# Streaming spectral filter, one core: tile 15 loaded in two transfers, next image's loads set among the stores, folds read from PSUM, turns in a second bank, three tiles in the pause

## The chip, the cores and the metric

The kernel runs on 1 core of one Trainium2 chip. The metric is the time of one execution on the device in microseconds (us); several executions give a median. "The trace" is one profiled execution. TensorE is PE in its rows, VectorE is DVE, ScalarE is ACT; SP is SyncE, which issues every DMA here and computes nothing.

## The reference, cut to what matters

```python
x_proj = jnp.einsum('mc,bchw->bmhw', w_in, x)          # x: (16, 256, 128, 128) -> 16 modes
fs = jnp.fft.fftshift(jnp.fft.fft2(x_proj, norm='ortho'), axes=(-2, -1))
mag_avg = jnp.abs(fs).mean(axis=1)                       # mean over the modes
energy = segment_sum(mag_avg * high_mask, bin_idx, 180)  # per image: 180 angles
...                                                      # smooth, two highest peaks, gain by angle
x_enh = jnp.fft.ifft2(jnp.fft.ifftshift(fs * gain, axes=(-2, -1)), norm='ortho').real
out = x + jnp.einsum('cm,bmhw->bchw', w_out, x_enh)
```

The output of an image needs the gain, the gain needs the energy of the whole spectrum, and so the whole image has to be read before its first output row. Each image is 16.8 MB in and 16.8 MB out, 537 MB for the 16 images.

## The kernel before, in words

A "batch" is one image. An image is 16 tiles of 8 rows; a tile is 128 channels by 2 channel blocks k by 1024 pixels, 1 MB. SBUF has 23 slots for tiles (`xs`): the 16 of an image stay there until its output is added in place, so 7 tiles (`SPARE`) of the next image fit beside them. Tile t of an image takes the slot of the tile 23 before it, that is, of tile t-7 of the image before for t of 7 and more.

Work on an image goes through these stages.

- **Streaming in.** `project(b, t)` multiplies a tile by `w_in` on PE (L386, 16 rows of a trace per tile) into PSUM bank 6, ACT copies it to SBUF (L565), `turn_tile` transposes it on PE (L397) into the other half of bank 6, and ACT copies the turned tile out (L575). Tiles 0 to 7 go into `xt` inside `image`; tiles 8 to 15 go to a small buffer `late_rows`, and DVE makes the sum and the difference of it with the mirrored rows (`fold`, L667 and L668).
- **The transform** starts when the last fold is done: L486 and L495 (two halves of the transform), magnitudes, sum over modes (L506), sums by angle (L518, L526), the choice of peaks and the gain as a chain of small DVE instructions (L726 to L776). PE is free in most of it and projects the first `AHEAD` = 2 tiles of the next image there; this stage is called the pause, since no output is made in it.
- **Back.** `back` (L535) is half of the inverse transform; four copies of 128x512 bring it from PSUM into `spectrum`, two on ACT (L634) and two on DVE (L781). They read each mode's 128 rows in a run and write them 16 elements apart (`by_mode`).
- **Streaming out.** `filter_rows` (L418) finishes 16 rows at a time in bank 7, `expand` (L437) multiplies by `w_out` into one of three buffers of two banks, and DVE adds the result to the tile in its slot (L674), 32 adds per image, each 128x1024. `ORDER` says which tile and block an add belongs to: 0 and 1 of block 0, 0 and 1 of block 1, then 2 and 3, and so on. SP stores each 512 KB when it is added (L338).

The stream of the old image and that of the new one are woven together by hand, in steps s = 0 to 16: step s expands the pairs of `EXPANDS[s]` for the old image (one pair, that is two adds, in steps 0 to 8, two pairs in steps 9 to 11, one in step 12, none later), turns tile s-1 of the new image and projects tile s. An expand has two halves, and its first waits until the add three buffers back is done. `keep_warm` (L403) is PE work with no use but to keep its clock up.

SP's program for an image is written out in `step`: 7 loads for the spare slots, 8 stores of the old image, then 3 stores before each load until `NEEDED` = 19 stores are issued, the remaining loads, the last 13 stores. A load waits until both stores of the tile that was in its slot have landed. Everything on SP is issued in this order.

## Time and profile before

| | us |
|---|---|
| median of 3 runs | 1517.73 (1515.62 to 1518.61) |
| the profiled execution | 1515.18 |
| its span, first to last instruction | 1513.2 |
| PE busy, share of the span | 1257.9, 83% |
| DVE busy | 891.0, 59% |
| ACT busy | 377.5, 25% |
| mean granted PE clock | 0.992 of full |
| HBM read and written | 270.39 MB and 268.44 MB |

Busy shares are of the whole span; the kernel repeats one pattern 15 times, and what limits it is read inside one repetition. A repetition is taken here from the start of L486 (the transform) of one image to that of the next, and "+41.0" means 41.0 us after such a start.

### The profile page before, as it was taken

How to read it: one execution, taken by the hardware profiler on the slowest of the kernel's cores; microseconds unless marked ns; L12 is line 12 of the kernel's file. 1: busy time of each engine (PE TensorE's matmuls, PEld its weight loads, DVE VectorE, ACT ScalarE, POOL GpSimd, SP SyncE). 2: the span in 40 equal slices, each digit the busy share in tenths (PEclk: the TensorE clock that was granted, in tenths of full speed). 3: DMA queues.
4: the chain of work that ended last, by engine and by line, in shares of the span. 5: the costliest groups of instructions: out<-in, count | busy, mean ns of one | idle time of the engine just before them, and what ended most of it. 6: DMA issues, size and time to landing. Idle time of an engine off the chain costs nothing.

```text
span 1513.2 us, 32870 instructions
## 1 busy us (share of the span) xinstructions
PE 1257.9 (83%) x14462; PEld 824.0 (54%) x14462; DVE 891.0 (59%) x1461; ACT 377.5 (25%) x961; POOL 0.2 (0%) x4
## 2 busy tenths in 40 slices
PE   7887888878888887888878888788888878888775
PEld 3654646555465554745546465554645546555463
DVE  0465674646647465565656746566474665656558
ACT  2322223232132322323222232321323213232220
POOL 0000000000000000000000000000000000000000
PEclk9999999999999999999999999999999999999988
DMA  9879799897989979899797998989899798997929
GB/s 363 328 287 417 298 385 395 327 416 301 408 340 378 417 293 415 334 379 414 298 413 305 380 411 305 417 305 409 351 362 416 298 415 336 376 415 284 415 115 379
DMA packets 144604, 540.95 MB, mean 357 GB/s; under 512 B 12752, under 2 KB 13136, under 8 KB 144336
## 3 DMA queue, kind: packets, MB, share of 16 engines
q1 hardware_dynamic: 144464, 538.87, 90.4%
q8 instruction: 114, 1.87, 0.5%
q14 instruction: 26, 0.21, 0.0%
HBM read 270.39 MB, written 268.44 MB: 356 GB/s over the span
## 4 chain that ended last, share of the span: by engine, by line
PE 64%; DVE 25%; ACT 4%; issue 3%; DMA 2%; SPq 2%; DVEq 0%; ACTq 0%
PE ps L437 20%; DVE x_slots L674 16%; PE ps L386 9%; PE ps L418 8%; PE ps L397 5%; PE ps L403 4%; PE ps L535 4%; PE ps L486 4%; PE ps L495 4%; PE ps L506 4%; DMA x_slots<-in_x 2%; ACT spectrum L634 2%; ACT late_rows L575 2%; SPq L332 2%; PE ps L518 1%
## 5 line engine op out<-in xcount | busy, mean ns | idle before, releaser
L674 DVE TENSOR_TENSOR x_slots<-ps,x_slots 128x1024 f32<-128x1024 f32 x512 | 602.5, 1218 | 254.5 <-PE ps L437 254.5
L437 PE MATMUL ps<-room,w_out_sb 32*128 32x256 f32 x4096 | 338.8, 418 | 127.9 <-DVE x_slots L674 127.9
L437 PEld LDWEIGHTS ps<-room,w_out_sb 32*128 32x128 f32 x4096 | 178.3, 185 | 250.2 <-issue 246.3
L386 PE MATMUL ps<-x_slots,w_in_sb 128*32 128x256 f32 x4096 | 274.4, 385 | 4.6 <-DMA x_slots<-in_x 3.9
L403 PE MATMUL ps<-mats_sb 128*128 128x256 bf16 x1358 | 192.6, 275 | 31.3 <-ACT late_rows L575 27.0
L565 ACT COPY projected<-ps 128x256 f32<-128x256 f32 x256 | 95.3, 372 | 381.4 <-PE ps L386 381.4
L403 PEld LDWEIGHTS ps<-mats_sb 128*128 128x128 bf16 x1358 | 123.0, 98 | 80.9 <-ACT late_rows L575 42.6
L386 PEld LDWEIGHTS ps<-x_slots,w_in_sb 128*32 128x32 f32 x4096 | 107.8, 109 | 103.7 <-issue 42.3
L418 PE MATMUL ps<-mats_sb,spectrum 128*128 128x128 f32 x1024 | 150.5, 290 | 14.0 <-ACT spectrum L634 11.3
L418 PEld LDWEIGHTS ps<-mats_sb,spectrum 128*128 128x128 f32 x1024 | 126.0, 194 | 56.6 <-issue 38.1
L397 PE MATMUL ps<-mats_sb,projected 128*128 128x128 f32 x512 | 112.1, 301 | 32.1 <-ACT projected L565 32.1
L667 DVE TENSOR_TENSOR image<-image,late_rows 128x128 f32<-128x128 f32 x128 | 36.7, 287 | 168.0 <-ACT late_rows L575 168.0
L582 ACT COPY room<-ps 128x256 f32<-128x256 f32 x128 | 47.7, 373 | 338.8 <-PE ps L418 338.8
L397 PEld LDWEIGHTS ps<-mats_sb,projected 128*128 128x128 f32 x512 | 51.4, 140 | 122.1 <-ACT projected L565 102.2
L696 DVE TENSOR_TENSOR image<-image 128x260 f32<-128x260 f32 x64 | 27.1, 423 | 93.8 <-ACT image L608 93.8
L535 PE MATMUL ps<-mats_sb,spectrum 128*128 128x128 f32 x512 | 63.9, 285 | 20.6 <-DVE spectrum L776 20.6
L535 PEld LDWEIGHTS ps<-mats_sb,spectrum 128*128 128x128 f32 x512 | 60.9, 198 | 25.0 <-DVE spectrum L776 18.3
L575 ACT COPY image<-ps 128x128 f32<-128x128 f32 x128 | 48.3, 378 | 96.3 <-PE ps L397 96.3
L575 ACT COPY late_rows<-ps 128x128 f32<-128x128 f32 x128 | 49.6, 388 | 86.9 <-PE ps L397 73.5
L486 PE MATMUL ps<-mats_sb,image 128*64 128x130 f32 x1024 | 60.3, 276 | 9.2 <-DVE image L668 9.2
L486 PEld LDWEIGHTS ps<-mats_sb,image 128*64 128x64 f32 x1024 | 56.4, 137 | 13.7 <-DVE image L668 13.7
L495 PE MATMUL ps<-image,mats_sb 128*128 128x260 f32 x256 | 61.1, 389 | 0.0
(54 smaller groups left out, 630.1 us busy)
## 6 DMA issues: line engine op xcount, KB each, us to landing
x_slots<-in_x SPq DMA_DIRECT2D x256, 1024.0 KB, 15.9
out<-x_slots SPq DMA_DIRECT2D x512, 512.0 KB, 10.3
bin_counts_sb<-in_bin_counts SPq DMA_DIRECT2D x1, 1150.5 KB, 18.7
mats_sb<-in_mats SPq DMA_DIRECT2D x1, 482.0 KB, 3.5
w_out_sb<-in_w_out_t SPq DMA_DIRECT2D x8, 16.0 KB, 11.5
theta_sb<-in_theta SPq DMA_DIRECT2D x1, 65.0 KB, 10.8
reach_sb<-in_reach SPq DMA_DIRECT2D x1, 65.0 KB, 11.4
w_in_sb<-in_w_in_t SPq DMA_DIRECT2D x1, 16.0 KB, 3.2
```

Source lines behind the costliest of these rows:

```text
L386: mm = nc.tensor.matmul(pj[BAND * j:BAND * j + BAND, :], w_in_sb[:, k, :], xs[:, b.slot(t), k, 2 * W * rows:2 * W * rows + 2 * W], start=( ...
L397: mm = nc.tensor.transpose(tr[:, to, :], pc[:, W * r:W * r + W], matrix["ident"])
L403: nc.tensor.matmul(ps[:, bank, 0:C], idle[:, 0:P], idle, start=True, stop=True, skip_group_check=True)
L418: mm = nc.tensor.matmul(yp[:, i, :], turned_rows[:, sine, half_block, rows, :], table, start=(sine == 0), stop=(sine == 1), skip_group_che ...
L437: mm = nc.tensor.matmul(expanded[n % 3][:, bank, columns], w_out_sb[rows, e, P * k:P * k + P], y_sb[block % 4][rows, :], start=True, stop= ...
L486: mm = nc.tensor.matmul(half[g][64 * d:64 * d + 64, m // 2, place], xt[:, MG * g + m, 64 * d:64 * d + 64], table, start=True, stop=True, t ...
L495: mm = nc.tensor.matmul(spec[g][:, c], matrix["fold"], half_done[:, MG * g:MG * g + MG, c, :], start=True, stop=True, skip_group_check=True)
L506: mm = nc.tensor.matmul(mag_sums, matrix["ident"], roots[g][:, HW_ * m:HW_ * m + HW_], start=(g == 0 and m == 0), stop=(g == GROUPS - 1 an ...
L535: mm = nc.tensor.matmul(back_h[g][:, m, :], spectrum[:, MG * g + m, 1:1 + P], matrix["back_h"], start=True, stop=True, skip_group_check=True)
L565: nc.scalar.copy(pc[:], pj).then_inc(pc_copied, 1)
L575: nc.scalar.copy(rows, src).then_inc(xt_written, 1)
L674: nc.vector.tensor_tensor(rows, expanded[n % 3], rows, ALU.add).then_inc(added, 1)
```

## The change

- `AHEAD` is 3: three tiles are projected and turned in the pause.
- The turned tiles go to bank 7 or bank 6, by a table `TURN_BANK`: to bank 6 where the same step filters rows (which are written to bank 7), else to bank 7. `late_rows` is gone: DVE folds tiles 8 to 15 straight from PSUM, and ACT no longer copies them. The fold reads and writes `xt` mode by mode, 128 elements apart.
- In a step both halves of the expand come first, then the turn, then the filtering. DVE folds between the two adds of a step.
- Most of the `WARM_BEFORE` products go; three others stand in steps 13 to 15, in bank 5.
- The back copies write rows outside and 4 modes inside: 4 elements in a run, read 128 elements apart in PSUM (`by_row`).
- Tile 15 of an image comes in two transfers, one per channel block, each with a semaphore of its own; `project` waits for the second one only after the products of the first.
- SP issues the 7 loads for the spare slots among the last stores of the image before instead of after all of them: the first one after store 23, 4 stores behind the one that frees its slot.

```diff
-AHEAD = 2
-WARM_BEFORE = {8: 16, 12: 4, 13: 4, 14: 4, 15: 4}
+AHEAD = 3
+WARM_BEFORE = {8: 16}
+FILTERED_IN = {s: ROWS_AT[e] for s, pairs in enumerate(EXPANDS) for e in pairs if e in ROWS_AT}
+TURN_BANK = [6 if t >= AHEAD and t + 1 in FILTERED_IN else 7 for t in range(TILES)]
...
+STORES_BETWEEN = 4
...
-        by_mode = turned.rearrange("p (h m) -> p m h", m=M)
+        by_row = turned.rearrange("p (h m) -> p h m", m=M)
...
-                sp.dma_start(xs[:, slot], x_tiles[b.number, t]).then_inc(x_loaded[slot], 16)
+                if t < TILES - 1:
+                    sp.dma_start(xs[:, slot], x_tiles[b.number, t]).then_inc(x_loaded[slot], 16)
+                else:
+                    for k in range(NK):
+                        sp.dma_start(xs[:, slot, k], x_tiles[b.number, t][:, k]).then_inc(last_loaded[k], 16)
...
+                spare = 0
                 if b.number > 0:
                     for n in range(issued, PAIRS):
                         store(b.before(), n)
+                        while (b.number + 1 < B and spare < SPARE
+                               and n >= ADDED[TILES - SPARE + spare, NK - 1] - 1 + STORES_BETWEEN):
+                            load(b.after(), spare)
+                            spare += 1
...
-                if t >= 1:
-
-                    pe.wait_ge(xt_written, b.at(TILES, t))
+                if t < TILES - 1:
+                    pe.wait_ge(x_loaded[b.slot(t)], b.loads(t) * 16)
+                wait_until_read(b, last_turn(6, t))
                 for k in range(NK):
+                    if t == TILES - 1:
+                        pe.wait_ge(last_loaded[k], b.at(16, 16))
...
-                    if pairs:
-                        expand(old, pairs[0], 0)
-                    if old and new and ahead <= s - 1:
-                        turn_tile(new, s - 1)
+                    for e in pairs:
+                        expand(old, e, 0)
+                        expand(old, e, 1)
+                        if e == pairs[0] and new and ahead <= s - 1:
+                            turn_tile(new, s - 1)
+                        if e in ROWS_AT:
+                            filter_rows(old, ROWS_AT[e], new, s)
+                    if old and new and not pairs:
                         turn_tile(new, s - 1)
...
+                        if old and not EXPANDS[s]:
+
+                            pe.wait_ge(added, old.at(PAIRS, PAIRS - 2))
+                            keep_warm(3)
...
-                    upper = xt[:, :, h:h + ROWS]
-                    nc.vector.tensor_tensor(xt[:, :, 64 + h:64 + h + ROWS], upper, late_rows[:], ALU.subtract)
-                    nc.vector.tensor_tensor(upper, upper, late_rows[:], ALU.add).then_inc(folded, 1)
+                    by_rows = lambda rows: rows.rearrange("p m (j r) -> p r j m", r=2)
+                    upper, lower = by_rows(xt[:, :, h:h + ROWS]), by_rows(xt[:, :, 64 + h:64 + h + ROWS])
+                    late = turns[TURN_BANK[t]].rearrange("p r (j m) -> p r j m", j=BANDS)[:, :, :, 0:M]
+                    nc.vector.tensor_tensor(lower, upper, late, ALU.subtract)
+                    nc.vector.tensor_tensor(upper, upper, late, ALU.add).then_inc(folded, 1)
...
-                    nc.vector.tensor_copy(by_mode[:, MG * g:MG * g + MG, :], back_h[g]).then_inc(v_copied, 1)
+                    nc.vector.tensor_copy(by_row[:, :, MG * g:MG * g + MG],
+                                          back_h[g].rearrange("p m n -> p n m")).then_inc(v_copied, 1)
```

What PE does in steps 1 to 3 of a stream, before. L418 is a filtering, L437 an expand (x8 both halves, x16 two whole steps), L386 a projection, L397 a turn:

```order
L418 MATMUL ps<-mats_sb,spectrum 128x128 x4
L437 MATMUL ps<-room,w_out_sb 128x256 x16
L418 MATMUL ps<-mats_sb,spectrum 128x128 x4
L386 MATMUL ps<-x_slots,w_in_sb 32x256 x8
L437 MATMUL ps<-room,w_out_sb 128x256 x4
L397 MATMUL ps<-mats_sb,projected 128x128 x2
L437 MATMUL ps<-room,w_out_sb 128x256 x4
L386 MATMUL ps<-x_slots,w_in_sb 32x256 x8
```

The same place after the change, where these are L463, L482, L421 and L439:

```order
L463 MATMUL ps<-mats_sb,spectrum 128x128 x4
L482 MATMUL ps<-room,w_out_sb 128x256 x16
L463 MATMUL ps<-mats_sb,spectrum 128x128 x4
L482 MATMUL ps<-room,w_out_sb 128x256 x8
L421 MATMUL ps<-x_slots,w_in_sb 32x256 x8
L482 MATMUL ps<-room,w_out_sb 128x256 x8
L439 MATMUL ps<-mats_sb,projected 128x128 x2
L463 MATMUL ps<-mats_sb,spectrum 128x128 x4
L421 MATMUL ps<-x_slots,w_in_sb 32x256 x8
```

Tile 2's projection and turn have left steps 2 and 3 for the pause, and a turn no longer stands between the halves of an expand.

PE from step 12 to the transform (L486), before; L403 is `keep_warm`:

```order
L437 MATMUL ps<-room,w_out_sb 128x256 x4
L403 MATMUL ps<-mats_sb 128x256 x4
L386 MATMUL ps<-x_slots,w_in_sb 32x256 x8
L397 MATMUL ps<-mats_sb,projected 128x128 x2
L403 MATMUL ps<-mats_sb 128x256 x4
L386 MATMUL ps<-x_slots,w_in_sb 32x256 x8
```

After, from the same expand on; L445 is `keep_warm`:

```order
L482 MATMUL ps<-room,w_out_sb 128x256 x8
L439 MATMUL ps<-mats_sb,projected 128x128 x2
L421 MATMUL ps<-x_slots,w_in_sb 32x256 x8
L439 MATMUL ps<-mats_sb,projected 128x128 x2
L421 MATMUL ps<-x_slots,w_in_sb 32x256 x8
L445 MATMUL ps<-mats_sb 128x256 x3
L439 MATMUL ps<-mats_sb,projected 128x128 x2
L421 MATMUL ps<-x_slots,w_in_sb 32x256 x8
```

The products that stood ahead of a projection now stand behind it, where PE waits for ACT's copy in any case.

SP's loads (L332) and stores (L338) for one image, from load 9 on, before:

```order
L332 DMA x_slots<-in_x 128x2x1024
L338 DMA out<-x_slots 128x1024 x3
L332 DMA x_slots<-in_x 128x2x1024
L338 DMA out<-x_slots 128x1024 x2
L332 DMA x_slots<-in_x 128x2x1024 x5
L338 DMA out<-x_slots 128x1024 x13
L332 DMA x_slots<-in_x 128x2x1024 x7
```

After (loads are L348, the halves of tile 15 L351, stores L357), from load 11 on:

```order
L348 DMA x_slots<-in_x 128x2x1024 x4
L351 DMA x_slots<-in_x 128x1024 x2
L357 DMA out<-x_slots 128x1024 x5
L348 DMA x_slots<-in_x 128x2x1024
L357 DMA out<-x_slots 128x1024 x3
L348 DMA x_slots<-in_x 128x2x1024
L357 DMA out<-x_slots 128x1024
L348 DMA x_slots<-in_x 128x2x1024
L357 DMA out<-x_slots 128x1024 x3
L348 DMA x_slots<-in_x 128x2x1024
L357 DMA out<-x_slots 128x1024
L348 DMA x_slots<-in_x 128x2x1024 x3
```

The 8 stores, the 3 before each load and the 2 before load 11 stand as they did; only the 13 stores and 7 loads behind load 15 are mixed.

## Rows read from the trace of the kernel before

**Rows 1.** Page, DMA queue: packets, MB, share of 16 engines' span.

```profile
q1 hardware_dynamic: 144464, 538.87, 90.4%
```

**Rows 2.** An instruction run once per image: ns min/median/max, first and last start.

```profile
L734 DVE COPY room<-ps x16: 161/161/161, 66.7 to 1449.2; 128x2 f32<-128x2 f32 x16
```

**Rows 3.** PE timeline: transform starts of two images; start us, us, ..., [idle before <-releaser].

```profile
697.33 0.89 PE L486 MATMUL ps<-mats_sb,image 128*64 128x130 f32 x12 [0.57 <-DVE image L668]
...
789.25 1.00 PE L486 MATMUL ps<-mats_sb,image 128*64 128x130 f32 x14 [0.57 <-DVE image L668]
```

**Rows 4.** Windows of that repetition: length, engines' busy us, PEclk, DMA share, GB/s.

```profile
697.30:724.00 26.70, 24.30 (x289) 19.94 (x289) 14.61 (x43) 9.96 (x24) 0.00 (x0) 1.00 0.94 377
724.00:729.00 5.00, 4.68 (x53) 3.77 (x53) 2.25 (x2) 0.74 (x2) 0.00 (x0) 1.00 0.03 11
729.00:738.30 9.30, 7.50 (x97) 4.25 (x92) 7.17 (x7) 1.71 (x5) 0.00 (x0) 1.00 0.91 360
738.30:743.30 5.00, 5.00 (x66) 2.63 (x58) 3.19 (x3) 1.28 (x4) 0.00 (x0) 1.00 0.95 267
743.30:781.60 38.30, 31.09 (x364) 17.68 (x360) 26.89 (x32) 7.80 (x21) 0.00 (x0) 1.00 1.02 407
781.60:789.30 7.70, 5.02 (x52) 2.45 (x52) 1.48 (x6) 2.02 (x6) 0.00 (x0) 1.00 1.03 420
```

**Rows 5.** SP timeline at load 7; an engine's row merges equal issues.

```profile
738.35 0.46 SPq L332 DMA_DIRECT2D x_slots<-in_x  x1
```

**Rows 6.** DMA issues at 768.2 to 768.5, load 15: KB, us from issue to landing.

```profile
x_slots<-in_x SPq DMA_DIRECT2D x1, 1024.0 KB, 13.3
```

**Rows 7.** DMA issues at 727.9 to 728.1, first store of an image.

```profile
out<-x_slots SPq DMA_DIRECT2D x1, 512.0 KB, 4.6
```

**Rows 8.** PE timeline, end of the stream (tiles 14 and 15).

```profile
783.22 1.07 PE L386 MATMUL ps<-x_slots,w_in_sb 128*32 128x256 f32 x16
...
786.25 1.07 PE L386 MATMUL ps<-x_slots,w_in_sb 128*32 128x256 f32 x16
787.81 0.44 PE L397 MATMUL ps<-mats_sb,projected 128*128 128x128 f32 x2 [0.49 <-ACT projected L565]
```

**Rows 9.** Timeline of all engines, ACT's copy of tile 15.

```profile
788.28 0.39 ACT L575 COPY late_rows<-ps 128x128 f32<-128x128 f32 x1 [0.53 <-PE ps L397]
```

**Rows 10.** PE timeline, steps 0 to 4 of the stream.

```profile
725.57 1.15 PE L437 MATMUL ps<-room,w_out_sb 32*128 32x256 f32 x16
...
730.67 1.15 PE L437 MATMUL ps<-room,w_out_sb 32*128 32x256 f32 x16 [1.40 <-DVE x_slots L674]
731.74 1.16 PE L418 MATMUL ps<-mats_sb,spectrum 128*128 128x128 f32 x8
732.83 1.07 PE L386 MATMUL ps<-x_slots,w_in_sb 128*32 128x256 f32 x16
...
734.84 0.71 PE L437 MATMUL ps<-room,w_out_sb 32*128 32x256 f32 x8
...
736.96 0.71 PE L437 MATMUL ps<-room,w_out_sb 32*128 32x256 f32 x8 [0.40 <-DVE x_slots L674]
```

**Rows 11.** Groups by line: busy us, mean ns | idle before, releaser.

```profile
L690 DVE COPY spectrum<-ps 128x260 f32<-128x260 f32 x128 | 47.0, 419 | 0.0
...
L603 ACT COPY image<-ps 128x520 f32<-128x520 f32 x64 | 37.9, 592 | 41.9 <-PE ps L486 41.9
L667 DVE TENSOR_TENSOR image<-image,late_rows 128x128 f32<-128x128 f32 x128 | 36.7, 287 | 168.0 <-ACT late_rows L575 168.0
...
L634 ACT COPY spectrum<-ps 128x512 f32<-128x512 f32 x32 | 30.0, 1038 | 92.5 <-PE ps L535 92.5
L781 DVE COPY spectrum<-ps 128x512 f32<-128x512 f32 x32 | 30.0, 1011 | 37.1 <-PE ps L535 37.1
```

**Rows 12.** Windows of the next image's stream, steps 0 to 3.

```profile
819.20:822.60 3.40, 1.69 (x22) 1.15 (x21) 3.21 (x4) 0.37 (x1) 0.00 (x0) 1.00 0.55 220
822.60:826.00 3.40, 3.40 (x22) 2.67 (x23) 2.27 (x3) 0.00 (x0) 0.00 (x0) 0.50 0.99 396
```

More of the change, by code:

```diff
@@ L305, in loads @@
             def loads(self, t):
-                return (TILES * self.number + t) // SLOTS + 1
+                use = TILES * self.number + t
+                earlier = range(self.slot(t), use, SLOTS)
+                return 1 + sum(u % TILES < TILES - 1 for u in earlier)
             def freed(self, t):
@@ L344, in step @@
                 issued = 0
-                for t in range(TILES):
-                    if b.number > 0 and t >= SPARE:
+                for t in range(SPARE if b.number > 0 else 0, TILES):
+                    if b.number > 0:
                         due = min(FIRST_STORES + STORES_PER_LOAD * (t - SPARE), NEEDED)
@@ L362, in step @@
                         store(b.before(), n)
+                        while (b.number + 1 < B and spare < SPARE
+                               and n >= ADDED[TILES - SPARE + spare, NK - 1] - 1 + STORES_BETWEEN):
+                            load(b.after(), spare)
+                            spare += 1
+                if b.number + 1 < B:
+                    for t in range(spare, SPARE):
+                        load(b.after(), t)
             batches(step)
@@ L394, in turn_tile @@
                 pe.wait_ge(pc_copied, b.at(TILES, t + 1))
+                tr = turns[TURN_BANK[t]]
+                if TURN_BANK[t] == 7:
+                    wait_until_read(b, last_turn(7, t))
+                    if b.number > 0 and t >= AHEAD:
+                        filtered = max(FILTERED_IN[s] for s in FILTERED_IN if s <= t)
+                        pe.wait_ge(y_copied, b.before().at(BLOCKS, filtered + 1))
                 for r in range(2):
@@ L398, in turn_tile, with keep_warm @@
                 mm.then_inc(transposed, 1)
-            def keep_warm(products, bank=7):
+            def keep_warm(products, bank=5):
                 for _ in range(products):
@@ L588, in stream @@
                 for s in range(TILES + 1 if new else TILES):
-                    if old and new and ahead <= s - 1:
+                    if old and new and ahead <= s - 1 < TILES // 2:
                         write_turned(new, s - 1)
```

48 lines of the change are left out of this document (25 added, 23 removed).

## The prediction

> **What bounds the kernel now.** I read the page first, then the waits inside one repetition, then DMA in windows. The kernel repeats one pattern: L734 runs once per image, and its 15 distances give (1449.2 - 66.7) / 15 = 92.17 us [rows 2]. One undisturbed repetition runs from 697.33 to 789.25, 91.92 us [rows 3]. What a repetition gains counts 15 times.
>
> DMA moves 538.87 MB on SP's queue [rows 1], 33.7 MB per image. Its windows show where it has slack [rows 4]: it runs at 420 GB/s where it carries one kind of transfer and is never short, at 407 with loads and stores mixed, stands still from 724 to 729 (share 0.03: all 7 spare loads have landed, no add has been made), runs at 360 while the first stores trickle in as DVE makes them, and drops to 267 for the 5 us after load 7 joins them. At full rate 33.7 MB is 80.2 us, so DMA has about 11 us to spare, half of it in that pause.
>
> The engines' chain is what ends last. Load 7 is issued at 738.35 [rows 5], +41.0. Load 15 is issued at about 768.3 and lands 13.3 later [rows 6], at 781.6 or +84.3. Its projection starts only at 786.25 [rows 8], 4.6 us later, because tiles 12 to 15 go one by one through project, ACT copy, turn, ACT copy, 786.25 - 783.22 = 3.03 us each [rows 8]. So the transform waits for the engines now, but the tile it waits for arrives only 4.6 us ahead of its use. A gain of over 4.6 us on the engines meets the DMA.
>
> **The change on the engines, part by part.**
> *Back copies.* Four copies, two after another on each of DVE and ACT, on the path between L535 and the first filtering: 1.01 us on DVE and 1.04 on ACT [rows 11]. They write 16 elements apart. L690 copies 260 elements from PSUM in runs in 0.42, and L603 520 in 0.59 [rows 11]; so 512 written in runs should take 0.59 on ACT and on DVE between 0.6 and 2 x 0.42 = 0.84, for which I take 0.68. The new reading, 128 elements apart in PSUM, has no row. Bounds: nothing gained, or, if such a read costs as much again as the strided write does (1.01 - 0.68 = 0.33 a copy), 0.65 lost if both costs still add. I take the write's gain, 2 x 0.33 = 0.65 us, since it is the one that rows show.
> In the Trainium skill, SBUF — State Buffer, section "Door 1: The DMA port swizzle", SBUF is said to have lines of 16 bytes, with full rate only where at least two accesses in a row hit one, and PSUM lines of 8 bytes. By that the writes get cheap and the reads dear, the copies would stay at 1.0 us, and the sum would come out at rival 2. The trace agrees on the written side (1.01 at 64 bytes apart); on the read side no row speaks.
> *A third tile in the pause.* A tile in the pause is a projection, ACT's copy and a turn; the next projection no longer waits for ACT's second copy. PE stands in keep-warm products there and waits for the gain, so the third tile costs nothing while the gain takes its time. Without that cover it would cost about 2 us. It takes tile 2 out of step 2. There PE is then as fast as DVE allows: steps 0 to 2 start (730.67 - 725.57) / 2 = 2.55 apart [rows 10]. Step 3 would start at 730.67 + 2.55 = 733.22 and its second half, with no turn between, 0.54 later at 733.76, where it is 734.84 now [rows 10]: 1.1 us earlier, and add 7, store 7 and load 7 with it.
> *Turn behind the expand, in its own bank.* PE's 0.40 wait for DVE ahead of the first half [rows 10] comes back in steps 4, 6 and 8; the turn now fills it: 3 x 0.4 = 1.2. In steps 9 to 11 a 0.4 us turn [rows 8] moves out from ahead of the second half into PE's wait for the next buffer: 3 x 0.4 = 1.2.
> *Folds from PSUM, no late_rows.* A fold is two instructions of 0.29 [rows 11]; written 128 elements apart I price each at 0.37 (the copies' penalty, 0.33 us over 512 elements, on 128), between 0.29 and 0.45. Per tile 12 to 15 the path loses ACT's copy and the keep-warm products: 3.03 becomes 1.56 (projection to turn, 786.25 to 787.81 [rows 8]) plus 0.37 to the next projection, 1.93. Three tiles give 3.3, step 12's own products and wait 0.7: 4.0. The fold itself is hidden behind the next tile, but for the last.
> Together the engines could start tile 15's projection 0.65 + 1.1 + 1.2 + 1.2 + 4.0 = 8.15 us earlier, at +88.9 - 8.15 = +80.8.
>
> **What is late next, and the sum.** Load 7 moves only by what lies ahead of it, 0.65 + 1.1: it is issued at +39.3. From its issue to load 15's landing DMA is busy throughout: 781.6 - 738.35 = 43.25 us, and SP's order in this stretch (11 stores, 9 loads) is unchanged. Nothing in the change makes it shorter, so load 15's second half lands at +39.3 + 43.25 = +82.55, 1.8 us after the engines could use it. From there: the second half of a projection, copy and turn 1.56 - 0.5 = 1.06; 0.47 to the first reader of the turn (787.81 to 788.28 [rows 8, 9]); folds and start of the transform 0.54 now (788.71, by 788.28 + 0.43, to 789.25 [rows 3, 9]), 0.70 with the dearer folds. That is 2.2, taken as 2.3. The split saves its half projection, 0.5, and nothing more. Repetition: +84.85.
> Then the rest of DMA's work: 13 stores and 7 loads, 14.2 MB, 33.7 us at 420 GB/s, would end at +116.3, that is +31.4 of the next repetition; the first store was ready at +30.6 and moves about 2 later. Until now these transfers ran apart, at 420; mixed, at 407 [rows 4], they take 1.1 more and push into the first stores. I add 0.5: 85.35.
> Gain 91.92 - 85.35 = 6.57, times 15 is 98.6; the last image's copies 0.65 and the first image's split and folds about 0.5. Span 1513.2 - 99.7 = 1413.5; its own time lay 2.0 above the span: 1415.5; the median of the runs shown lies 2.5 above that execution: **1418**.
>
> **Rivals.**
> *1. The engines stay the bound.* If the 5 us at 267 GB/s after load 7 go (they cost (1 - 267/420) x 5 = 1.8) and the first stores find a freer queue, the landing meets +80.8, and the repetition is 80.8 + 1.56 + 0.47 + 0.70 = 83.5: 8.4 x 15, time 1390; small gains I left at nothing would make it 1378. For it: this drop has no visible cause. Against: the order of transfers around load 7 is the same, and it costs at least 1.8 to leave. 0.18.
> *2. Copies no faster, or slower.* 0.65 to 1.3 back in each repetition, passed on in full since load 7 hangs on it: 1428, at worst 1438. 0.15.
> *3. TensorE's clock falls in every image.* In the next image PE was busy 1.69 of 3.40 us, then the granted clock was 0.50, that is 1.2 GHz, for 3.4 us [rows 12], in steps 0 to 3. That costs at most 1.7. The change takes tile 2 and its projection out of just these steps and thins the keep-warm products, so the stretch in which PE waits for DVE grows. 13 more falls are 22 us: 1440. Against: each single step there is as full as before. 0.12.
> *4. Slower: SP blocks.* Each spare load now waits for a store with only 4 stores issued behind it, all else on SP behind the load. An unqueued store takes 4.6 us to land [rows 7], 4 stores of 0.52 MB carry 4 x 1.25 = 5 us at 420 GB/s. If the queue runs dry at each of the 7 loads, the pause's slack (under 1 us) is gone and all of it counts. Up to 0.9 us a load it only eats the gain of 6.5; at 1.7 a load, half of 4.6 - 1.25, it is 11.9 a repetition: about 1596. Against: 5 us of transfers cover it by a little. 0.05.
> The forecast keeps 0.48; 0.02 is left for no change.
>
> **The numbers.** The likeliest case alone gives 1410 to 1426: folds at 0.29 or 0.45 are 2 x 0.08 x 15, 2.4 either way, the mixing term 0 or 1.1, 8 either way. With rivals 2 and 3 above and rival 1 below: 1378 to 1440, which leaves out rival 4 and the far ends. A change under 0.2% (3 us) can't be told from none in this kernel. Faster 0.94, same 0.02, slower 0.04.
>
> **What would show it.** Load 7 at about +39.3 and tile 15's second half landing at +82 to +83, with PE's projections of tiles 8 to 15 waiting for x_slots transfers where hardly any wait now; L634 and L781 at 0.6 to 0.7; DMA's share near full all through, the idle 5 us of the pause shrunk to under 1; the fold instructions at 0.37; granted clock still 0.99. Wrong if projections wait for nothing (rival 1), if the copies are still 1.0 (rival 2), if the clock reads 0.97 or less (rival 3), or if DMA shows holes while SP waits for stores (rival 4).

## The result, and the profile after

The changed kernel takes 1424.22 us (median of 4 runs, 1422.06 to 1425.13) against 1516.67 for the kernel before in the same session (1513.17 to 1518.61): ratio 0.9391, 95% interval 0.9369 to 0.9412. The forecast was 1418, its range 1378 to 1440. The profiled execution spans 1421.7 us.

The page after: span, busy time, DMA's queue, the chain of work that ended last by engine, then groups of instructions by line (busy us, mean ns | idle before, releaser). They answer [rows 1, 11].

```profile
span 1421.7 us, 32316 instructions
PE 1190.7 (84%) x14132; PEld 806.0 (57%) x14132; DVE 906.8 (64%) x1461; ACT 316.4 (22%) x833; POOL 0.2 (0%) x4
q1 hardware_dynamic: 144720, 538.87, 97.4%
PE 41%; DMA 35%; DVE 19%; SPq 2%; issue 2%; ACT 1%; DVEq 0%
L421 PE MATMUL ps<-x_slots,w_in_sb 128*32 128x256 f32 x4096 | 277.8, 387 | 67.1 <-DMA x_slots<-in_x 65.7
L713 DVE TENSOR_TENSOR image<-image,ps 128x128 f32<-128x128 f32 x128 | 50.3, 393 | 112.8 <-PE ps L439 112.8
```

The same chain on the page before:

```profile
PE 64%; DVE 25%; ACT 4%; issue 3%; DMA 2%; SPq 2%; DVEq 0%; ACTq 0%
```

DMA's queue is now busy for 97.4% of the span, where it was 90.4% [rows 1]. DMA makes 35% of the chain that ended last, where it made 2%, and projections (L421, before L386) wait 65.7 us for tiles. The folds (L713) take 0.39 each, 0.29 before [rows 11].

Three instructions by their source line (ns min/median/max, first and last start): the two back copies, which answer L781 and L634 [rows 11], and the one that runs once per image, which answers [rows 2].

```profile
L828 DVE COPY spectrum<-ps x32: 680/686/692, 76.6 to 1372.4; 128x512 f32<-128x512 f32 x32
L677 ACT COPY spectrum<-ps x32: 586/589/592, 76.6 to 1372.2; 128x512 f32<-128x512 f32 x32
L781 DVE COPY room<-ps x16: 161/161/163, 66.4 to 1360.1; 128x2 f32<-128x2 f32 x16
```

The mean repetition is (1360.1 - 66.4) / 15 = 86.25, 5.92 less than 92.17. One of them, from the transform at 655.03 to the next at 741.64 (86.61), in windows (length, engines' busy us, PEclk, DMA share, GB/s); it answers [rows 4].

```profile
655.00:661.00 6.00, 5.97 (x74) 5.49 (x75) 0.39 (x2) 3.23 (x7) 0.00 (x0) 1.00 0.99 309
661.00:684.00 23.00, 21.21 (x249) 15.83 (x249) 13.77 (x44) 7.07 (x21) 0.00 (x0) 1.00 1.02 411
684.00:694.30 10.30, 7.89 (x99) 5.57 (x99) 9.56 (x9) 1.12 (x3) 0.00 (x0) 1.00 0.99 392
694.30:701.00 6.70, 6.66 (x85) 4.46 (x84) 5.52 (x5) 2.29 (x6) 0.00 (x0) 1.00 0.96 285
701.00:739.20 38.20, 29.24 (x362) 17.19 (x360) 26.29 (x34) 5.61 (x15) 0.00 (x0) 1.00 1.02 414
739.20:741.60 2.40, 2.03 (x21) 0.92 (x17) 1.03 (x4) 0.37 (x1) 0.00 (x0) 1.00 0.87 350
```

The 5 us in which DMA stood still are gone: its share is near 1 everywhere. What it still loses against 420 GB/s is rate: (1 - 285/420) x 6.7 = 2.2 us after load 7 (1.8 before) and a new loss of (1 - 309/420) x 6 = 1.6 in the first 6 us, where the first spare loads join the queue behind few stores.

SP's timeline at load 7 answers [rows 5]; then the end of the stream on PE, which answers [rows 3, 8] (start us, us, [idle before <-releaser]).

```profile
694.33 1.13 SPq L348 DMA_DIRECT2D x_slots<-in_x  x1
```

```profile
736.78 1.07 PE L421 MATMUL ps<-x_slots,w_in_sb 128*32 128x256 f32 x16 [1.43 <-DMA x_slots<-in_x]
...
738.72 1.21 PE L421 MATMUL ps<-x_slots,w_in_sb 128*32 128x256 f32 x16
...
741.64 0.55 PE L534 MATMUL ps<-mats_sb,image 128*64 128x130 f32 x6 [0.35 <-DVE image L714]
```

The weight loads inside tile 15's projection show when its second half was there:

```profile
739.28 0.16 PEld L421 LDWEIGHTS ps<-x_slots,w_in_sb 128*32 128x32 f32 x8 [0.41 <-DMA x_slots<-in_x]
```

Load 7 is issued at 694.33 - 655.03 = +39.3. PE waits 1.43 for tile 14 and 0.41 for tile 15's second half, which is there at 739.25, +84.2. The transform starts 2.4 later. The engines now wait for the last tile; before, it had been there for 4.6 us.

DMA issues of that repetition (KB, us from issue to landing): load 15's halves answer [rows 6], the first two stores [rows 7].

```profile
x_slots<-in_x SPq DMA_DIRECT2D x2, 512.0 KB, 12.7
```

```profile
out<-x_slots SPq DMA_DIRECT2D x2, 512.0 KB, 5.1
```

A window of an earlier image, in its steps 2 and 3, answers [rows 12]:

```profile
257.00:258.00 1.00, 1.00 (x16) 0.76 (x8) 0.48 (x1) 0.00 (x0) 0.00 (x0) 0.50 1.07 401
```

The clock still falls there in single images: in three of the 15 repetitions, where it was two before. The mean granted clock is 0.988 (0.992 before).

### The profile page after: what moved, and what is told of

Its sections match the earlier page's. It is cut to its first block, busy times and chain, and to the rows that moved or that the text cites. A ratio compares the mean times of both kernels' runs of the same rounds, so it can differ in the third digit from the quotient of the medians.

```text
span 1421.7 us, 32316 instructions
## 1 busy us (share of the span) xinstructions
PE 1190.7 (84%) x14132; PEld 806.0 (57%) x14132; DVE 906.8 (64%) x1461; ACT 316.4 (22%) x833; POOL 0.2 (0%) x4
## 3 DMA queue, kind: packets, MB, share of 16 engines
q1 hardware_dynamic: 144720, 538.87, 97.4%
## 4 chain that ended last, share of the span: by engine, by line
PE 41%; DMA 35%; DVE 19%; SPq 2%; issue 2%; ACT 1%; DVEq 0%
DMA x_slots<-in_x 21%; DMA out<-x_slots 13%; PE ps L482 11%; DVE x_slots L720 9%; PE ps L421 6%; PE ps L583 4%; PE ps L534 4%; PE ps L543 4%; PE ps L554 4%; PE ps L463 3%; PE ps L439 2%; SPq L348 2%; DVE spectrum L828 1%; PE ps L566 1%; PE ps L445 1%
## 5 line engine op out<-in xcount | busy, mean ns | idle before, releaser
L482 PE MATMUL ps<-room,w_out_sb 32*128 32x256 f32 x4096 | 298.9, 405 | 100.5 <-DVE x_slots L720 99.8
L421 PE MATMUL ps<-x_slots,w_in_sb 128*32 128x256 f32 x4096 | 277.8, 387 | 67.1 <-DMA x_slots<-in_x 65.7
L482 PEld LDWEIGHTS ps<-room,w_out_sb 32*128 32x128 f32 x4096 | 195.9, 187 | 189.3 <-issue 183.1
L421 PEld LDWEIGHTS ps<-x_slots,w_in_sb 128*32 128x32 f32 x4096 | 106.0, 109 | 169.4 <-DMA x_slots<-in_x 100.3
L445 PE MATMUL ps<-mats_sb 128*128 128x256 bf16 x1028 | 153.1, 275 | 4.3 <-DMA mats_sb<-in_mats 4.3
L463 PE MATMUL ps<-mats_sb,spectrum 128*128 128x128 f32 x1024 | 146.1, 286 | 4.6 <-DVE spectrum L828 4.6
L463 PEld LDWEIGHTS ps<-mats_sb,spectrum 128*128 128x128 f32 x1024 | 126.5, 194 | 32.3 <-issue 23.2
L439 PE MATMUL ps<-mats_sb,projected 128*128 128x128 f32 x512 | 111.7, 300 | 21.5 <-ACT projected L612 18.9
L445 PEld LDWEIGHTS ps<-mats_sb 128*128 128x128 bf16 x1028 | 90.8, 99 | 58.5 <-issue 42.8
L713 DVE TENSOR_TENSOR image<-image,ps 128x128 f32<-128x128 f32 x128 | 50.3, 393 | 112.8 <-PE ps L439 112.8
L439 PEld LDWEIGHTS ps<-mats_sb,projected 128*128 128x128 f32 x512 | 51.4, 140 | 103.2 <-ACT projected L612 58.0
L583 PE MATMUL ps<-mats_sb,spectrum 128*128 128x128 f32 x512 | 62.6, 281 | 12.6 <-DVE spectrum L823 12.6
L583 PEld LDWEIGHTS ps<-mats_sb,spectrum 128*128 128x128 f32 x512 | 59.7, 195 | 16.8 <-DVE spectrum L823 10.1
L554 PEld LDWEIGHTS ps<-image,mats_sb 128*128 128x128 f32 x512 | 59.6, 192 | 1.1
```

Source lines behind the costliest of these rows:

```text
L421: mm = nc.tensor.matmul(pj[BAND * j:BAND * j + BAND, :], w_in_sb[:, k, :], xs[:, b.slot(t), k, 2 * W * rows:2 * W * rows + 2 * W], start=( ...
L439: mm = nc.tensor.transpose(tr[:, to, :], pc[:, W * r:W * r + W], matrix["ident"])
L445: nc.tensor.matmul(ps[:, bank, 0:C], idle[:, 0:P], idle, start=True, stop=True, skip_group_check=True)
L463: mm = nc.tensor.matmul(yp[:, i, :], turned_rows[:, sine, half_block, rows, :], table, start=(sine == 0), stop=(sine == 1), skip_group_che ...
L482: mm = nc.tensor.matmul(expanded[n % 3][:, bank, columns], w_out_sb[rows, e, P * k:P * k + P], y_sb[block % 4][rows, :], start=True, stop= ...
L554: mm = nc.tensor.matmul(mag_sums, matrix["ident"], roots[g][:, HW_ * m:HW_ * m + HW_], start=(g == 0 and m == 0), stop=(g == GROUPS - 1 an ...
```

## The experiments

Each changes the changed kernel by the edit shown, unless said otherwise. Ratios are to the kernel before. The mean repetition comes from the same once-per-image row as above, in the one profiled execution; that execution can lie some us off the median (1434.35 for the old back copies, whose median is 1430.26).

| edit | us | ratio, interval | mean repetition |
|---|---|---|---|
| none (the changed kernel) | 1424.22 | 0.9391, 0.9369 to 0.9412 | 86.25 |
| old back copies | 1430.26 | 0.9420, 0.9399 to 0.9441 | 86.83 |
| old place of the spare loads | 1460.76 | 0.9621, 0.9600 to 0.9642 | 88.69 |
| half of each load | 1358.91 | 0.8955, 0.8936 to 0.8975 | 81.83 |
| STORES_BETWEEN 8 | 1465.21 | 0.9658, 0.9637 to 0.9679 | 88.75 |
| engines' parts only | 1448.60 | 0.9548, 0.9531 to 0.9564 | 87.66 |
| AHEAD 2 | 1447.01 | 0.9536, 0.9517 to 0.9554 | 87.88 |
| load 7 earlier | 1436.15 | 0.9473, 0.9454 to 0.9491 | 87.01 |
| tile 15 in one transfer | 1427.65 | 0.9427, 0.9402 to 0.9452 | 86.21 |
| before, with the new SP order | 1516.67 | 1.0000, 0.9988 to 1.0013 | 92.15 |
| STORES_BETWEEN 6 | 1422.06 | 0.9369, 0.9350 to 0.9389 | 86.17 |
| AHEAD 2, products kept | 1425.61 | 0.9414, 0.9389 to 0.9439 | 86.19 |
| STORES_BETWEEN 6, more products | 1422.88 | 0.9383, 0.9368 to 0.9398 | 86.14 |

### Old back copies

```diff
-nc.scalar.copy(by_row[:, :, MG * g:MG * g + MG], back_h[g].rearrange("p m n -> p n m"))
+nc.scalar.copy(by_mode[:, MG * g:MG * g + MG, :], back_h[g])
```

(The same on DVE.)

> The changed kernel with the back copies as they were (each mode's rows in a run, written 16 elements apart), 1.01 and 1.04 us instead of 0.69 and 0.59. Theory D (a repetition is: load 7's issue, then a stretch of busy DMA, then tile 15): load 7 hangs on the copies, so 2 x 0.33 = 0.65 us come back in each of 15 repetitions, about 1434. Theory F (DMA is full all through, and the copies are hidden): no change, 1424.

1430.26, 6 us over the changed kernel, with intervals that overlap by a little (0.9399 to 0.9441, 0.9369 to 0.9412); the forecast's 0.65 a repetition would be 10. It lies between the two theories. The copies are back at the old durations:

```profile
L828 DVE COPY spectrum<-ps 128x512 f32<-128x512 f32 x32 | 30.0, 1011 | 36.0 <-PE ps L583 36.0
L677 ACT COPY spectrum<-ps 128x512 f32<-128x512 f32 x32 | 30.0, 1037 | 71.3 <-PE ps L583 71.3
```

So the write 64 bytes apart had cost 0.33 and 0.45 us a copy. The read 512 bytes apart in PSUM costs nothing that can be seen: ACT takes 0.589 for 512 elements, and L603 took 0.592 for 520 read in runs [rows 11]. Rival 2 falls. For DVE no row has 512 elements read in runs, so this takes an estimate: by the formula of the Trainium skill, VectorE: DVE Perf Modes, section "The TRN2 errata — SBUF-src ops pay a fixed extra latency per instruction", with no speed-up factor, 512 elements from PSUM are (120 + 512) / 0.96 GHz = 658 ns, and the 260 of L690 are 396. The traces have 686 and 419 [rows 11], both some 25 ns above it, so the strided read shows no penalty of its own. The 8-byte PSUM lines that the forecast weighed (the Trainium skill, SBUF — State Buffer, section "Door 1: The DMA port swizzle") do not show in these two engines' copies.

### Half of each load

```diff
+some = slice(0, ROWS * W if TILES * b.number + t < SLOTS else ROWS * W // 2)
-sp.dma_start(xs[:, slot], x_tiles[b.number, t]).then_inc(x_loaded[slot], 16)
+sp.dma_start(xs[:, slot, :, some], x_tiles[b.number, t][:, :, some]).then_inc(x_loaded[slot], 16)
```

(Tile 15's two transfers likewise. Half of each load is left out, so the output is not the reference's; the engines do the same work.)

> The changed kernel with DMA relieved: from the 24th tile on a load brings only the first half of each row block (2 KB instead of 4 KB per partition and channel block), so the output is not the reference's; the engines' work is the same. 8.4 MB less per image, 20 us of DMA. Theory D or F: PE never waits for a load, the repetition falls to the engines' own length, 82.2 to 83.5: 1424 - 15 x (2.8 to 4.1) = 1363 to 1383. Rival (the engines are the bound): 1424.

1358.91, a little below what was expected. In the waits of this kernel (us in total, times, longest) the projections' wait for tiles, 65.7 in the changed kernel, is nearly gone:

```profile
PE ps L422 <- DMA x_slots<-in_x: 4.0, 11, 1.4
```

So this is the engines' own length. The once-per-image instruction by its source line:

```profile
L782 DVE COPY room<-ps x16: 161/161/163, 66.5 to 1294.0; 128x2 f32<-128x2 f32 x16
```

(1294.0 - 66.5) / 15 = 81.83 a repetition, 4.4 under the changed kernel's. It is DMA that the changed kernel waits for, and rival 1, with 83.5, had the engines still 1.7 too long.

### Old place of the spare loads, and the new place alone

```diff
-                               and n >= ADDED[TILES - SPARE + spare, NK - 1] - 1 + STORES_BETWEEN):
+                               and n >= PAIRS):
```

> The changed kernel with SP's old order: all 7 spare loads behind the last store, AHEAD still 3. Theory D, with the backlog counted: 13 stores of 1.25 us lie ahead of load 0 and tile 2's load is the third behind them, so the third projection in the pause waits until about +21, and the gain's products start some 2.5 us late: 1424 + 15 x 2.5 = 1462. Rival: the third tile waits, but DMA was the limit and its total is the same, so nothing is lost: 1424. A gain, if mixing loads and stores in the pause is what slows DMA there (the 6 us at 309 GB/s after the transform's start): 1424 - 15 x 1.6 = 1400.

The other way round, the kernel before with SP's new order and nothing else:

```diff
+while (b.number + 1 < B and spare < SPARE
+       and n >= ADDED[TILES - SPARE + spare, NK - 1] - 1 + STORES_BETWEEN):
+    load(b.after(), spare)
+    spare += 1
```

> The kernel before with SP's new order alone: spare loads among the last stores, 4 stores behind the one that frees the slot. Theory D: there the engines end each repetition, 4.6 us behind the last landing, so nothing is gained: 1517, and the slow packets after the transform's start appear (1.6 us of DMA) and are hidden. Rival (SP blocks on its waits): slower than 1520.

Both came out within 2 us of what was expected. The new order is worth nothing to the kernel before (1516.67, as without it) and 36.5 us to the changed one. It moves transfers into a time in which DMA was idle, and in the kernel before nothing waited for them. In the changed kernel the pause follows closer on the last landing, and tiles 0 to 2 must have landed in it, ahead of the back stage. How much of the 36.5 us hangs on tile 2 being one of them is not told apart: no run has the old order with two tiles in the pause and nothing else changed. PE's timeline of the pause with the old order:

```profile
777.93 1.07 PE L421 MATMUL ps<-x_slots,w_in_sb 128*32 128x256 f32 x16 [2.00 <-DMA x_slots<-in_x]
...
780.39 1.93 PE L421 MATMUL ps<-x_slots,w_in_sb 128*32 128x256 f32 x16 [0.22 <-DMA x_slots<-in_x]
...
785.13 3.73 PE L583 MATMUL ps<-mats_sb,spectrum 128*128 128x128 f32 x32
```

PE waits 2.00 for the first of these tiles, and the next projection takes 1.93 where 1.07 is usual: the clock has fallen to 1.2 GHz (the mean granted clock of the run is 0.970). The back stage (L583) starts with no idle time before it, so it is behind the tiles now and no longer behind the gain: at +23.7 of this repetition (transform at 761.45), where it stands at 675.85 - 655.03 = +20.8 in the changed kernel.

### The engines' parts only

AHEAD 2, old copies, old place of the spare loads, tile 15 in one transfer; the turns in two banks, the folds from PSUM and the thinned products stay. Of the edit the first line is shown; the rest puts the old lines of the other parts back.

```diff
-AHEAD = 3
+AHEAD = 2
```

> Of the change only the engines' part in the stream: turns behind the expand and in two banks, folds from PSUM, fewer keep-warm products. AHEAD is 2, the copies, SP's order and tile 15's single load are as before. Theory D: the engines now could start tile 15 about 6 us earlier, but only 4.6 us lie between its landing and its use; load 7 comes 0.4 earlier (no turn ahead of step 3's second half), so the repetition is 40.6 + 43.3 + 2.3 + 0.5 = 86.7 to 87.5: 1440 to 1452. Theory E (the engines' gains add, and DMA limits only with all parts together): 91.9 - 1.2 - 1.2 - 4.0 = 85.5, 1422.

1448.60: three quarters of the whole gain, 68 of 92 us, with nothing changed on DMA's side. The time is in theory D's range, but its sum, 86.7 to 87.5, is not how it comes about. Six of the 15 repetitions take 86.2 to 86.9, with load 7 at +40.5. In the other nine PE's clock falls in the pause, the back stage starts late or takes longer, and the mean is 87.66 (mean granted clock of the run 0.978). The six are as long as the changed kernel's 86.25 but for 0.3 us, so by these rows most of the 24 us that the other parts of the change add is that these nine go: tiles land in time for the pause, and the clock holds there.

### STORES_BETWEEN 8 and 6

```diff
-STORES_BETWEEN = 4
+STORES_BETWEEN = 8
```

> The changed kernel with each spare load 8 stores behind the one that frees its slot, instead of 4. Theory S (a load that joins a short queue of stores makes DMA slow for some us): the 6 us at 309 GB/s after the transform's start go, 1.6 us in each repetition, while tile 2's load comes later by some stores, but lands before it is wanted or up to 2 us late: 1400 to 1425. Theory M (slow is any first mixing of loads and stores): the slow stretch moves with the first load and stays as long; 1424 to 1450, by what tile 2 waits.

1465.21, outside both. The slow stretch at the start of the transform is indeed gone (418 GB/s against 309), as the first of these windows shows, but it is paid for in the second, where DMA's share is 0.92 and PE's clock 0.94:

```profile
673.40:679.40 6.00, 6.00 (x75) 5.49 (x76) 0.45 (x2) 3.29 (x7) 0.00 (x0) 1.00 1.03 418
679.40:706.00 26.60, 22.34 (x248) 16.42 (x246) 13.60 (x42) 6.98 (x21) 0.00 (x0) 0.94 0.92 372
```

PE's timeline in that pause, tiles 1 and 2 and the back stage:

```profile
691.03 1.07 PE L421 MATMUL ps<-x_slots,w_in_sb 128*32 128x256 f32 x16 [1.24 <-DMA x_slots<-in_x]
...
694.86 1.68 PE L421 MATMUL ps<-x_slots,w_in_sb 128*32 128x256 f32 x16 [1.83 <-DMA x_slots<-in_x]
...
697.71 4.16 PE L583 MATMUL ps<-mats_sb,spectrum 128*128 128x128 f32 x32
```

The back stage starts at +24.3 (transform at 673.37), 3.5 late, and everything queued on PE behind tile 2 with it. A tile that is to be projected in the pause has a due time there, and it is short.

With 6:

> The changed kernel with STORES_BETWEEN 6 for 4: each spare load stands two stores later on SP's queue. With 8 it took 1465, with all 13 stores ahead 1461, with 4 it takes 1424. Theory M (what counts is when tiles 0, 1 and 2 land, since the three of them are to be projected before the gain is ready): tile 1 and tile 2 land about 2.4 us later, which is over the slack of tile 2 (0 to 1.0) and about that of tile 1 (2.5), so the first add moves from +28.9 to +30 to +31 and the time is 1435 to 1455. Theory S (what counts are the slow packets at the start of the transform, which fewer stores behind a load bring): they get milder, and the time is 1415 to 1424.

1422.06. Theory M had tile 2's lateness right and its price wrong: PE has 0.44 us of idle time ahead of the back stage (its row stands under AHEAD 2), which takes up most of it, and the first add stays at +28.9 in most images; in two the back stage does start 1.3 and 2.1 us late. Theory S has the time. Still, the gain is 2 us and the intervals of the two ratios overlap: it is not told apart from the changed kernel. One repetition of it, first the 6 us in which the changed kernel moves 309 GB/s, then the whole cut at load 7 (695.08) and at tile 15's landing:

```profile
655.80:661.80 6.00, 5.96 (x74) 5.48 (x75) 0.38 (x2) 3.22 (x7) 0.00 (x0) 1.00 1.03 415
...
655.80:695.08 39.28, 35.09 (x419) 26.87 (x420) 23.68 (x52) 11.41 (x30) 0.00 (x0) 1.00 0.98 398
695.08:738.60 43.52, 36.12 (x446) 21.73 (x444) 32.19 (x38) 7.92 (x21) 0.00 (x0) 1.00 1.02 390
```

The changed kernel cut in the same way:

```profile
655.00:694.33 39.33, 35.10 (x419) 26.92 (x420) 23.75 (x52) 11.41 (x30) 0.00 (x0) 1.00 1.01 390
694.33:739.25 44.92, 35.92 (x445) 21.62 (x443) 31.83 (x38) 7.90 (x21) 0.00 (x0) 1.00 1.01 395
```

And the kernel before:

```profile
697.30:738.35 41.05, 36.54 (x433) 27.97 (x433) 24.02 (x51) 12.47 (x31) 0.00 (x0) 1.00 0.82 329
738.35:781.60 43.25, 36.05 (x426) 20.31 (x418) 30.08 (x34) 9.03 (x25) 0.00 (x0) 1.00 1.01 391
```

From load 7's issue to the last landing DMA runs at 391, 395 and 390 GB/s: the rate did not change. What it carries did: 43.25 x 391 = 16.9 MB before, 44.92 x 395 = 17.7 MB after, 43.52 x 390 = 17.0 MB with 6 stores between. The 0.8 MB more are transfers that were still queued when load 7 was issued. These are single repetitions, the changed kernel's a long one (86.61) and the other a short one (85.21), and they show the effect too large. Cut in the same way in each of the 15 repetitions, the mean stretch is 43.70 us and 17.04 MB before, 44.30 us and 17.41 MB after, and 43.83 us and 17.12 MB with 6 stores between. So the backlog is 0.4 MB, and with 6 it all but goes. But then load 7 itself goes out later on the mean (+39.87 for +39.53), and the time stays where it was.

### Load 7 earlier

```diff
-FIRST_STORES = 8
-STORES_PER_LOAD = 3
+FIRST_STORES = 6
+STORES_PER_LOAD = 2
```

> The changed kernel with FIRST_STORES 6 for 8 and STORES_PER_LOAD 2 for 3: load 7 is issued behind 6 stores, about one step (2.5 us) earlier, +36.7 for +39.2, and the loads behind it move up too. Theory F (in the changed kernel the DMA queue is full from the first add on, so each transfer that goes earlier pushes another one back, and the amount from the transform to load 15's landing stays the same but for two stores): the stretch from load 7's issue to load 15's landing gets longer by what load 7 gained, less the stores that now fall behind load 15; 1415 to 1430, and the slow stretch (packets well over 200 ns) moves with load 7. Theory D (load 15's landing hangs on load 7's issue plus a fixed 43 to 44 us, as the prediction had it): 2.5 us less in each of 15 repetitions, 1386.

1436.15. Theory D would have 1386; it falls. Theory F has the direction, and the time is 6 us past its range, for a reason that it lacked: the queue does not stay full. SP's wait ahead of load 15 in one repetition (us in total, times, longest), and the window behind its end:

```profile
SPq L351 <- DMA out<-x_slots: 8.3, 1, 8.3
```

```profile
826.00:830.00 4.00, 3.34 (x29) 1.16 (x21) 0.69 (x2) 0.37 (x1) 0.00 (x0) 0.50 0.79 215
```

Load 7 comes 2.0 us earlier in this repetition (+37.3), but load 15 nearly 8 later (+78.5 for +70.7). Its slot is free only when store 19 has landed, and SP now issues three more loads ahead of store 19. When it lands, only load 14 is left in the queue, and DMA's share falls to 0.79, at 215 GB/s. Over the 15 repetitions the stretch from load 7 to the last landing carries what it did (17.5 MB for 17.4), but at 375 GB/s for 393, and it is 2.3 us longer where load 7 gained 1.8. That is 0.5 of the 0.76 us that a repetition loses. The rest stands behind the landing. PE at tile 13, and the window of the stream's end with the granted clock:

```profile
825.38 1.93 PE L421 MATMUL ps<-x_slots,w_in_sb 128*32 128x256 f32 x16 [2.14 <-DMA x_slots<-in_x]
```

```profile
824.00:836.00 12.00, 9.62 (x69) 3.90 (x69) 2.52 (x8) 1.12 (x3) 0.00 (x0) 0.57 0.94 331
```

PE waits 2.14 in one piece, the clock falls, and the projections of tiles 13 to 15 run at half speed; from landing to transform it is 2.66 on the mean for 2.41. The Trainium skill tells of such waits in TensorE: Matmul & The Clock Gate, section "HAM oscillation — how this bites in real kernels": a wait for a transfer between bursts of products lets the clock drop, and the next burst starts cold. The trace agrees, with 1.93 for 1.07.

### Tile 15 in one transfer

```diff
-                for k in range(NK):
-                    sp.dma_start(xs[:, slot, k], x_tiles[b.number, t][:, k]).then_inc(last_loaded[k], 16)
+                sp.dma_start(xs[:, slot], x_tiles[b.number, t]).then_inc(x_loaded[slot], 16)
```

> The changed kernel with tile 15 loaded whole. Theory D: the whole projection, 1.0 us, stands behind the landing instead of half of it: 0.5 a repetition, 1432. Rival: two transfers cost DMA as much as they give, 1424.

1427.65; the interval reaches over the changed kernel's. The end of the stream, tile 15 and the transform:

```profile
738.27 1.07 PE L414 MATMUL ps<-x_slots,w_in_sb 128*32 128x256 f32 x16 [0.48 <-DMA x_slots<-in_x]
...
741.05 0.33 PE L527 MATMUL ps<-mats_sb,image 128*64 128x130 f32 x2 [0.34 <-DVE image L707]
```

From landing to transform 2.8 instead of 2.4: the split is worth 0.4 in each image at that place (0.5 forecast). The mean repetition hardly shows it (86.21): on the mean the stretch from load 7 to the last landing is 0.34 shorter than the changed kernel's, and that takes it back. So what lies behind the landing is not passed on in full while DMA's queue is full.

### AHEAD 2, without and with its products

```diff
-AHEAD = 3
+AHEAD = 2
```

> The changed kernel with two tiles in the pause. Theory D: tile 2's projection is back in step 2, ahead of add 7, store 7 and load 7; of the 1.1 us that the third tile gave, 0.4 came from the turn's new place and stays. 0.7 a repetition, about 1435. Rival (DMA is full, so load 7's issue does not matter): 1424.

1447.01, a loss of 23 us, twice what was expected. PE's timeline of one pause:

```profile
769.22 0.27 PE L445 MATMUL ps<-mats_sb 128*128 128x256 bf16 x1
771.86 5.47 PE L583 MATMUL ps<-mats_sb,spectrum 128*128 128x128 f32 x32 [2.37 <-DVE spectrum L823]
```

and the granted clock in its windows (PEclk is the third number from the right):

```profile
770.00:772.00 2.00, 0.14 (x1) 0.14 (x2) 1.86 (x8) 0.00 (x0) 0.00 (x0) 1.00 1.02 420
...
773.00:774.00 1.00, 1.00 (x6) 1.00 (x6) 0.58 (x1) 0.00 (x0) 0.00 (x0) 0.50 1.04 426
```

The changed kernel at the same place, with tile 2's projection in between:

```profile
675.14 0.27 PE L445 MATMUL ps<-mats_sb 128*128 128x256 bf16 x1
675.85 3.84 PE L583 MATMUL ps<-mats_sb,spectrum 128*128 128x128 f32 x32 [0.44 <-DVE spectrum L823]
```

Without tile 2 PE waits 2.37 for the gain, the clock falls to 1.2 GHz, and the back stage takes 5.47 for 3.84: 1.63 on the path. It is over 5.2 long in 11 of the 15 repetitions. So the loss may not be the tile's place at all. The second kernel keeps AHEAD 2 and puts the keep-warm products of the pause back as they were:

```diff
-                        keep_warm(2)
+                        keep_warm(4)
                         turn_tile(b, t)
-                    keep_warm(1)
+                        keep_warm(6)
+                    keep_warm(2)
```

> The changed kernel with AHEAD 2 (which alone took 1447, with a granted clock of 0.970 and 22 falls) and the keep-warm products of the pause as they were before the change (4 ahead of each turn, 6 behind it and 2 at the end, for 2, none and 1). Theory C (a good part of what AHEAD 2 loses is TensorE's clock, which fell at +32 to +33 in most images because PE stood idle ahead of the first steps): those falls go, the mean clock is back at 0.98 or more, and the time is 1430 to 1438; the rest, 0.7 to 1 us a repetition, is tile 2's projection in step 2. Theory P (all of the loss is the place of tile 2): 1445 to 1450, whatever the clock does.

1425.61, below what even theory C expected, and not told apart from the changed kernel. Its back stage is fast again:

```profile
673.62 3.84 PE L583 MATMUL ps<-mats_sb,spectrum 128*128 128x128 f32 x32 [0.94 <-DVE spectrum L824]
```

The third tile in the pause is worth nothing by itself here. Load 7 goes out 0.6 us later without it (692.67 - 652.81 = +39.9), and that is no loss: the stretch from there to the last landing is 43.70 on the mean for 44.30. What the third tile did was the work of the products that the same change took away.

### STORES_BETWEEN 6, more products

```diff
-                        keep_warm(2)
+                        keep_warm(4)
                         turn_tile(b, t)
+                        if t < AHEAD - 1:
+                            keep_warm(6)
...
+                    if old and new and s == 1:
+                        keep_warm(8, 6)
```

> The kernel with STORES_BETWEEN 6 (1422) and more keep-warm products where PE stands idle: 4 for 2 ahead of each turn in the pause, 6 behind the turns of tiles 0 and 1, and 8 in step 1 of the stream, where PE waits 1.4 us for DVE now that tile 2 is projected in the pause. In the kernel with STORES_BETWEEN 6 the repetitions without a fall of the clock are 85.2 to 85.5 long, those with one 86.0 to 89.0, and 5 such falls stand in its 15 repetitions. Theory C (the falls cost that time, and idle time of PE at the start of the stream brings them): most of the 5 go, the mean repetition is 85.2 to 85.6 and the time 1409 to 1418. Theory N (they come from elsewhere, or the products cost as much as they save): 1419 to 1426.

1422.88: theory N. What the expectation says of the repetitions without a fall is too narrow: in the trace of the kernel with 6 stores between the eleven without one take 85.2 to 87.4, 85.7 on the mean, so the falls had less to give back than it reckoned. The falls at the start of the stream do go, but with three tiles in the pause the products no longer fit in front of the back stage, which starts with no idle time before it:

```profile
677.42 3.73 PE L585 MATMUL ps<-mats_sb,spectrum 128*128 128x128 f32 x32
```

That is +21.5 (transform at 655.89) for +20.8. Saved and lost come out even. No version that loads all of its input beat the changed kernel by more than its interval.

## Why the prediction was right, and where a term was off

**What bounds it, before and after.** Right. The engines had 4.6 us before they would meet the DMA, and they met it: half loads give 81.83, the real ones 86.25.

**Back copies.** 0.68 and 0.59 were forecast, 0.686 and 0.589 measured; the reading costs nothing. With the old copies load 7 goes out 0.59 later (+39.83 where no clock falls), for the 0.65 that was forecast. How much of it reaches the time is less sure: 0.58 a repetition by the profiled execution (86.83 - 86.25), which was the slowest of its four, 0.40 by the medians (6.0 / 15).

**Third tile.** Forecast as 1.1 us on load 7, the turn that leaves step 3 included. Measured 0.6 for the tile (+39.9 with AHEAD 2) and 0.6 for the turn's new place (+40.46 in the undisturbed repetitions of the engines' parts alone, +41.03 before). In the time the tile is worth nothing. The cover that the text named for it (keep-warm products while the gain takes its time) was the right one to name, but it works the other way too: once those products are thin, the tile is what keeps the clock up. Rival 3 had this mechanism and looked for it in steps 0 to 3. In the changed kernel it does happen there in three images, where a projection or filtering runs slow and load 7 goes out 1.2 late. By the mean granted clock 2 x (1 - 0.988) x 1421.7 = 34 us of the span are at half speed, 24 before; 18 us of each lie in the last image.

**Turns, folds, end of the stream.** 8.15 us was the sum for the engines. Folds cost 0.39 for the 0.37 assumed. The engines' own 81.83 is 1.7 less than the 83.5 that the sum gave, so it was 1.7 too small; which of its terms was, no run tells apart. It cost nothing, as DMA decides. Tile to tile at the end of the stream is 738.72 - 736.78 = 1.94 for the 1.93 forecast.

**Load 7** at +39.3: measured +39.3 in the repetition shown, +39.5 on the mean with the late ones.

**DMA from load 7 to the last landing.** This is the term that was mis-sized. Forecast: 43.25 unchanged, and 0.5 (bounds 0 to 1.1) for the mixing of loads and stores in the pause. In the repetition shown it is 44.9. The mean repetition, 86.25 less 39.3, less 0.24 for the three late load 7s (3 x 1.2 / 15), less 2.4, leaves 44.3: 0.55 more than 43.75. Two things make it up. The forecast read its 43.25 from one repetition; in the kernel before the same stretch is 43.50 on the mean of the twelve undisturbed ones and 43.70 on that of all 15, so 0.25 to 0.45 was missing before anything changed. And the mixing costs 44.30 - 43.70 = 0.6 where 0.5 was forecast. The rate held (390 GB/s before, 393 after, on the mean); what grew is the backlog. Mixed with stores the spare loads run at some 310 GB/s in their first 6 us, not at 407, and 0.4 MB more are left when load 7 joins the queue.

The forecast also had the landing hang on load 7 as if this stretch were fixed. It gives way: load 7 0.6 later (AHEAD 2, products kept) made it 0.6 shorter, and 1.8 earlier (FIRST_STORES 6) made it 2.3 longer.

**Landing to transform** 2.4 for 2.3.

**The sum.** The repetition is 86.25 for 85.35: 0.24 + 0.55 + 0.1. Times 15 this is 13.5 us. Against it stands that the undisturbed 91.92 was taken off the span where the mean of before was 92.17 (3.8 us), and 1.5 at both ends: 8.2 in the span, 1421.7 for 1413.5. The median lies 2.5 above the span, not 4.5: 6.2 in the time, 1424.2 for 1418. The bound, the copies and load 7 were right for the reason given; that a miss of 13.5 us shrank to 6 is luck, since the other errors happened to go against it.

**The rivals.** 1 falls by the waits for tiles (65.7 us), 2 by the copies, 4 since DMA shows no hole: SP waits for stores (31.2 us in the repetition shown), but while the queue is full. Its mechanism is real all the same, as FIRST_STORES 6 showed at load 15. Its 4.6 us for an unqueued store is the rare case: the first store of an image lands after 2.7 in 13 of 15 repetitions of the trace before. 3 came true in part: one more image than before, and not 13.

## What to carry to other kernels

Before an engine is made faster, look how long the last transfer has landed when it is used: that margin is about what the engines' side can give (4.6 us here, and the engines' parts alone gave 4.5 a repetition), and after it only the order and the bulk of transfers count, each in a full queue at the cost of another. Where idle filler work and real work fill the same wait, either one can go for nothing (1424.22 and 1425.61); with both gone the clock can fall, and with it a stage that lies behind the wait gets slower (1447.01). And a reordering that measures as nothing on the old kernel (1516.67 both times) can be worth 36 us on the next one.

## What the runs showed of the hardware

- A copy of 512 elements from PSUM, read 512 bytes apart, takes 0.589 on ACT, where 520 read in runs took 0.592, and 0.686 on DVE, where no run has the other reading. Read in runs and written 64 bytes apart into SBUF it takes 1.04 and 1.01.
- One queue that is busy throughout (share 0.96 and more) still loses rate at certain places: 309 and 285 GB/s for 6 to 7 us where loads join a queue of few stores, 411 to 414 elsewhere in the same repetition. With 6 or 8 stores between, the first such place reads 415 and 418. Why a short queue brings it is not shown.
- Ahead of one and the same stage PE waited 2.37 us in one kernel and 0.94 in another; in the first the granted clock then fell to 0.50, in the second it did not.
